# Who issues the transfer of the lower half's shift rows in stage one: GpSimd in place of ScalarE

**Profiler page.** The page is one execution under the profiler, slowest core; times in us unless marked ns, Lnnn a source line. Parts: engine busy times, 40 slices in busy tenths (PEclk is TensorE's granted clock), DMA queues, the critical chain, the costliest instruction groups (busy, mean ns, idle before and its releaser), DMA issues. The chain is left out here.

```text
span 444.1 us, 8796 instructions; the slowest of 8 cores (438.2 to 444.1 us)
## 1 busy us (share of the span) xinstructions
PE 407.4 (92%) x3260; PEld 290.9 (65%) x3260; DVE 309.9 (70%) x712; ACT 261.3 (59%) x488; POOL 134.5 (30%) x192
## 2 busy tenths in 40 slices
PE   8999899999999999957999997999979998879995
PEld 8546455544555544326788877798757997648984
DVE  5467688999999995014755765677989556998444
ACT  3465677777786877934535442445557753489432
POOL 4539903213054220307000002000856101973010
PEclk9999999999999999985999998799969999999999
DMA  4313523022151510308650000000000000000000
GB/s 106 103 40 72 104 22 77 11 67 61 18 125 37 118 49 3 81 1 222 177 174 1 1 1 1 1 0 3 1 0 1 0 2 2 0 1 1 2 1 24
DMA packets 19164, 19.02 MB, mean 43 GB/s; under 512 B 11159, under 2 KB 16328, under 8 KB 19122
## 3 DMA queue, kind: packets, MB, share of 16 engines
q1 hardware_dynamic: 15362, 12.02, 10.4%
q0 software_dynamic: 3712, 6.41, 7.0%
q10 hardware_dynamic: 48, 0.03, 0.0%
HBM read 11.84 MB, written 0.79 MB: 28 GB/s over the span
## 5 line engine op out<-in xcount | busy, mean ns | idle before, releaser
L921 DVE TENSOR_REDUCE a1m_maxima<-a1m_side 128x1 f32<-128x512 f32 (+1 forms) x208 | 126.3, 666 | 18.3 <-PE a1m_side L687 17.8
L863 ACT ACTIVATE a1m_probs<-a1m_score 128x1024 f32<-128x1024 f32 (+1 forms) x104 | 105.6, 1024 | 28.2 <-PE a1m_score L750 27.9
L687 PE MATMUL a1m_side<-a_k,a_q 64*128 64x512 f32 (+1 forms) x256 | 74.3, 407 | 0.4 <-DMA a_k<-a_k_lo 0.3
L750 PE MATMUL a1m_score<-a_q,a_k 64*128 64x256 f32 (+1 forms) x416 | 73.2, 308 | 0.3 <-DVE a_k_lo L471 0.3
L781 PE MATMUL a1m_o<-a1m_probs,a_v 128*9 128x256 f32 (+1 forms) x832 | 64.4, 381 | 4.3 <-ACT a1m_probs L863 2.1
L687 PEld LDWEIGHTS a1m_side<-a_k,a_q 64*128 64x128 f32 x256 | 38.7, 184 | 41.5 <-issue 20.2
L750 PEld LDWEIGHTS a1m_score<-a_q,a_k 64*128 64x128 f32 (+1 forms) x416 | 46.6, 181 | 7.7 <-issue 6.9
L341 POOL DMA_DIRECT2D a_k<-a_k_hi x28 | 14.2, 514 | 70.5 <-ACT a1m_shift_rows L836 52.3
L2042 ACT ACTIVATE arena<-e_score,e_bias_s,e_inverse_s 128x128 f32<-128x128 f32 (+1 forms) x64 | 30.1, 489 | 6.7 <-DVE e_bias_s L2184 6.5
L1757 POOL TENSOR_TENSOR e_inverse_s<-e_norms_s,t_minus_half 128x8 f32<-128x8 f32 x16 | 26.6, 1667 | 14.6 <-DVE e_norms_s L2160 14.0
L1752 POOL TENSOR_TENSOR e_rstd_s<-e_var_s,t_minus_half 128x2 f32<-128x2 f32 x8 | 5.6, 701 | 79.7 <-DVE e_var_s L2074 79.6
(11 more groups left out here) (318 smaller groups left out, 865.6 us busy)
## 6 DMA issues: line engine op xcount, KB each, us to landing
arena<-in_L_ffn_W_dram POOLq DMA_DIRECT2D x16, 128.0 KB, 3.6
m_wqkv<-in_L_ffn_wqkv_dram SPq DMA_DIRECT2D x2, 768.0 KB
a_k<-a_k_hi SPq DMA_DIRECT2D x28, 50.0 KB
a_k<-a_k_hi POOLq DMA_DIRECT2D x28, 50.0 KB, 2.5
a_k<-a_k_lo POOLq DMA_DIRECT2D x28, 50.0 KB, 3.5
a_k<-a_k_lo SPq DMA_DIRECT2D x28, 50.0 KB
m_w<-in_L_ffn_W_dram SPq DMA_DIRECT2D x1, 1364.0 KB, 7.7
a_ctx<-in_ctx_dram SPq DMA_DIRECT2D x2, 576.0 KB
```

The source lines that it names most:

```text
L687: mm = pe.matmul(side[bank][:, j * width:(j + 1) * width], q4[b][rows, h0 // 2 + p, qt * P:(qt + 1) * P], k4[n % SLOTS][rows, p, at:at + w ...
L750: return pe.matmul(score_ps[step % 2][0:n, cols], k4[g % SLOTS][rows, p, t * P:t * P + n], q4[b][rows, h0 // 2 + p, :], start=True, stop=True)
L863: act.activation(probs[step % NPB][0:n, :], score_ps[step % 2][0:n, :], ACT.Exp, scale=float(HD1) ** -0.5).then_inc(probs_done, 1)
L921: dve.tensor_reduce(to, from_, X, ALU.max).then_inc(max_done, 1)
```

**Timings so far.**

- time, median of 3: 446.39 us (445.71 to 448.06)
- profiled execution: 445.93 us, span of its slowest core 444.1 us
- spans of the 8 cores: 438.2 to 444.1 us
- busy share of the span: PE 92%, DVE 70%, ACT 59%, POOL 30%
- exponentials of stage one (L863, ACT): 104, 1024 ns each, 28.2 us idle ahead of them
- value matmuls (L781, PE): 832, 381 ns each, 4.3 us idle ahead of them
- key placements (L341, POOL): 28 issues, 514 ns each

**Computes.**

```python
def _L0_xattn_ref(x, y, wq, bq, wk, bk, wv, bv, wo, bo):
    N_HEADS, DIM_HEAD = 16, 8
    q = (x @ wq + bq).reshape(B, Sq, H, D).transpose(0, 2, 1, 3)
    k = (y @ wk + bk).reshape(B, -1, H, D).transpose(0, 2, 1, 3)
    v = (y @ wv + bv).reshape(B, -1, H, D).transpose(0, 2, 1, 3)
    scores = jnp.einsum('bhqd,bhkd->bhqk', q, k) / jnp.sqrt(jnp.asarray(D, x.dtype))
    attn = jax.nn.softmax(scores, axis=-1)
    out = jnp.einsum('bhqk,bhkd->bhqd', attn, v)
    return out.transpose(0, 2, 1, 3).reshape(B, Sq, E) @ wo + bo
...
```

**Modification.** The issue of the lower half's transfer moves from ScalarE, behind its copy of the shift rows, to GpSimd, ahead of the keys that GpSimd places. For groups 6 and 7, where GpSimd places no keys, it stands ahead of the experts' load. Each half gets semaphores of its own, and whoever waited for both transfers on one semaphore waits on two.

```diff
-SHIFT_ROWS_IN = 16 * 2
+SHIFT_ROWS_IN = 16
...
-        shift_in = [sem(f"shift_in{i}") for i in range(2)]
+        shift_in = [[sem(f"shift_in{i}{part}") for part in ("upper", "lower")] for i in range(2)]
...
             eng.dma_start(q4[b][at:at + 2, h0 // 2:h0 // 2 + QP, :].bitcast(F32),
-                          shift_rows[g % 2][QH * i:QH * i + QH, :].bitcast(F32)).then_inc(shift_in[g % 2], 16)
+                          shift_rows[g % 2][QH * i:QH * i + QH, :].bitcast(F32)).then_inc(shift_in[g % 2][i], 16)
...
             def load(g):
-                pool.wait_ge(shift_in[g % 2], SHIFT_ROWS_IN * (g // 2 + 1))
+                for part in shift_in[g % 2]:
+                    pool.wait_ge(part, SHIFT_ROWS_IN * (g // 2 + 1))
                 k.load_experts(pool, g - 4)
 
             for g in range(NGRP - 2):
                 pool.wait_ge(shift_done, g + 1)
+                place_shift(pool, g, 1)
                 may_place(pool, g + 2)
                 for part in range(2):
                     a.place_keys(pool, g + 2, 1, part)
...
             for g in range(NGRP - 2, NGRP):
+                pool.wait_ge(shift_done, g + 1)
+                place_shift(pool, g, 1)
                 load(g)
...
                 if t == 0:
-                    pe.wait_ge(shift_in[g % 2], SHIFT_ROWS_IN * (g // 2 + 1))
+                    for part in shift_in[g % 2]:
+                        pe.wait_ge(part, SHIFT_ROWS_IN * (g // 2 + 1))
...
                     if n >= 2:
-                        act.wait_ge(shift_in[n % 2], SHIFT_ROWS_IN * (n // 2))
+                        for part in shift_in[n % 2]:
+                            act.wait_ge(part, SHIFT_ROWS_IN * (n // 2))
                     act.copy(shift_rows[n % 2][:], banks[bank][0:2 * QH, 0:S]).then_inc(shift_done, 1)
-                    act.wait_ge(shift_done, n + 1)
-                    place_shift(act, n, 1)
```

**Predicted.** The prediction took TensorE to set the pace in steady stage one, fed by ScalarE's exponentials, with VectorE nearly as full. It summed 446.4 - 1.7 + 0.2 to about 444.9 us, range 443.3 to 447.0.

**Outcome.** The kernel now needs 0.61% less time.

| | before | changed |
|---|---|---|
| time, median (14 runs each) | 446.44 us | 443.27 us |
| ratio, changed to before | | 0.9939 (95% interval 0.9923 to 0.9954) |
| spans of the 8 cores, profiled execution | 438.2 to 444.1 us | 436.9 to 441.9 us |
| mean granted clock of core 3, the slowest | 0.962 | 0.957 |

The change makes the kernel 0.6% faster: 3.2 us between the medians, 2.7 us by the ratio, 2.1 to 3.4 us by its interval. One of the fourteen runs of the changed kernel was slow (481.05 us, one die at a lower granted clock), and the ratio leaves it out.

The account below looks back on a forecast made before the run.

Parts of the forecast that it names:

- Only part of the issue lay on the path: Stage one, each group: of ScalarE's 0.66 us issue, only 0.39 us delays the exponential; value matmuls idle 0.31 us for it.
- Nothing was counted for group 0: Stage one, group 0: no gain expected from freeing ScalarE; only the other seven groups counted, at about 0.3 us each.
- -1.7 us for the gain: Stage one, seven groups: at most 2.1 us of TensorE idling saved, counted as 1.7 because VectorE is nearly as full.
- +0.2 us for late rows in the last group: Last group, whose steps carry no maxima: less slack for the later rows, so 0.2 us taken back.
- the likeliest outcome named: Whole kernel: time within 0.5% of before, chance 0.58; faster by over 0.5% had 0.29.
- The step that the rows now land later: Lower half's rows: GpSimd starts about 1.0 us later, landing takes 2.6 us, leaving 0.7 us before the next group's scores.
- The strongest way to a slower kernel: Late GpSimd starts or landings make seven groups' first scores wait 0.7 us each: 449.6 us; slower by over 0.5%, chance 0.13.

Follow-up runs that it names:

- the repeated comparison: The changed kernel, unaltered, timed again beside the kernel before on one chip: 443.06 us beside 446.13, ratio 0.9928.

**Why the prediction was right, and where it missed.**

**The main cause.** ScalarE's issue of the small transfer that places the shift rows, 0.62 us a group, stood in front of an exponential that TensorE was waiting for. Without it TensorE's idling for the probabilities fell from 2.1 to 0.5 us, and the six periods from the copy of the shift rows in group 1 to that in group 7 got 0.25 to 0.36 us shorter each. In all, stage one got 2.0 us shorter for the mean of the eight cores. With a ScalarE issue of the same size put back, and GpSimd issuing as in the changed kernel, the kernel took 445.92 us, which is the time of before (ratio 0.9989, 0.9967 to 1.001).

**Only part of the issue lay on the path: right.** The prediction said that the exponential would start 0.39 us earlier, since its score ends in the middle of the issue, and that the value matmuls' 0.31 us of idling would go. Measured: 0.37 us (0.46 us from score to exponential became 0.09), and no idling. With both halves issued by ScalarE the kernel shows the difference: with no slack left the second issue cost 0.65 us a group in steady groups. Nothing was counted for group 0, and the period behind its copy stayed at 23.58 us on four cores; on the other four, where the issue took 1.49 us and not 1.22, it got 0.16 us shorter.

**The size: about right for the issue, and one term that wasn't there.** The prediction had -1.7 us for the gain and +0.2 us for late rows in the last group, 1.5 us together. On the core whose trace it had read the gain is 1.8 us: 1.75 us in six periods and 0.07 us behind the last copy. The mean core has 2.0 us, with group 0 on four cores and two waits for keys that didn't come again in that size. The late rows cost nothing: the last group's were there 1.3 us ahead of its first scores. The forecast was 444.9 us; measured were 443.27 us beside 446.44. The result lies at the lower edge of the range (443.3 to 447.0), and the likeliest outcome named, a change within 0.5%, is not what came: it is 0.6%. About a microsecond of the measured gain has another source than the terms of the sum, and it takes the result to that edge.

**The step that the rows now land later: wrong in most groups.** The prediction read it in group 1: GpSimd starts 1.0 us after ScalarE did, and the transfer takes the 2.6 us of a 50 KB key transfer. Group 1 went just so: 2.6 us, and 0.7 us of slack, as said. But behind the copies of groups 2 to 7 GpSimd starts only 0.3 us late, and its 4 KB take 1.7 to 1.8 us on that core. In the kernel before, the same rows took 3.1 to 3.2 us in groups 2 to 5 and were there only 0.3 to 0.5 us ahead of the first scores in groups 2 to 4. So there the rows now land earlier, with 1.2 to 1.3 us of slack. Group 0, which the prediction left out, came nearest to a wait: GpSimd issued its rows 3.1 to 3.7 us after the copy, they took 3.1 to 3.8 us, and of 5.8 us of slack 0.4 us were left on three cores.

**What is left over.** The interval of the ratio begins at 2.1 us, the timelines show 2.0, and the medians differ by 3.2 us. The rest lies between the slowest core and the mean one. Over the executions of which every core's span is known (29 and 19) the mean core's span is 2.1 us shorter, as stage one shows, and the slowest core's 2.7 us: it lies 2.6 us above the mean in the kernel before and 2.0 us in the changed one. Behind stage one the cores of the profiled execution take 246.1 to 250.6 us in the kernel before, under the same work, and 245.8 to 251.0 in the changed one, so the slowest core is made there. Why the cores lie closer together after the change is open. Waits for keys are a small part at most: one core of the profile of before lost 0.8 us to one and another 0.3 us, and one core of the changed kernel lost 0.2. A higher clock in later stages is not what the runs show: in the repeated comparison the mean clock was lower (0.968 against 0.972).

**The strongest way to a slower kernel didn't come.** It was that the rows land too late for the next group's first scores, in seven groups by 0.7 us. After group 0 the smallest margin of the changed kernel on that core was the 0.7 us of group 1 (out at 67.10, landed by 69.7, wanted at 70.39); at 120 us it was 1.2 us (out at 119.42, landed by 121.25, wanted at 122.46). The Trainium skill, "DMA: Bandwidth & Descriptors", section "Anatomy of one DMA — SWDGE (gpsimd) path", gives some 2.0 us of fixed time for each transfer of GpSimd, nearly whatever its size. The 1.7 to 1.8 us seen for 4 KB in six groups and the 2.6 us seen for 50 KB and for group 1's 4 KB lie around it; group 0's 3.5 us lies well above. But the way is near. With the rows moved behind four key transfers of the same queue they took 3.9 us and the kernel 477.28 us. With the transfer on SyncE, ahead of SyncE's keys but with GpSimd's keys going out first, it took 3.4 us and the kernel 447.92 us. The place ahead of the keys is as much a part of the change as the engine.

**What to carry to other kernels.**

An issue on an engine that feeds the busiest one costs what is left of it after the input of the next instruction is ready: here about 0.3 us of 0.62. Read it as the gap between the producer's end and the consumer's start, and cross-check it with the busiest engine's own waits. Give the issue to an engine that idles, but put it ahead of that engine's bulk transfers, look at what the other queues send at that moment, and compare issue plus landing of a transfer of its own size with the moment at which the data is wanted. Do this for every group: here group 1 alone had 2.7 us of slack before the change and 0.7 us after it, group 3 had 0.3 and then 1.2 us.

**What the runs showed of the hardware.**

- A small transfer gets slow behind and beside larger ones, whichever queue it is on. 4 KB of rows mostly took 1.7 to 1.8 us where both engines' keys went out after them. They took 2.6 to 3.3 us from SyncE and ScalarE where GpSimd's 50 KB key transfers went out 0.3 us after the copy (groups 2 to 5 of the kernel before), and 2.6 to 3.4 us from GpSimd where SyncE's went out ahead of them (groups 1 to 5, with the upper half back on ScalarE). From SyncE, behind its other half and with GpSimd's keys out first, they took 3.0 to 3.5 us, and from GpSimd, behind four of its own 50 KB transfers, 3.9 us. Where a group had no keys to place, they took 1.7 to 2.2 us in all of these kernels. No run changed the keys' time alone.
- Waits of TensorE can cost twice their length. After waits of about 2.5 us the granted clock was 0.78 and then 0.65 for some 6 us, and 15.3 us of waits became 33.5 us. Waits of 0.3 to 0.45 us left the clock alone: with both halves on SyncE the stretch of 124 to 128 us with such a wait kept 1.00. The Trainium skill, "TensorE: Matmul & The Clock Gate", section "HAM oscillation — how this bites in real kernels", describes waits for a transfer between short bursts of matmuls that bring the clock down, so that the matmuls after them run cold. The trace agrees that the clock falls after such a wait, here with long stretches of matmuls between the waits (0.78 and 0.65 after 2.5 us).
- The clock can part the cores of one execution. With both halves' issues on ScalarE, core 5 fell to 0.50 for the 8 us from 48 to 56 and core 1 kept 1.00 in that time, under the same program; their first periods were 28.75 and 24.12 us.
- An issue of the same 4 KB held ScalarE 0.62 us in steady groups of the kernel before, and in its group 0 1.22 us on four cores and 1.49 us on the other four.
